# Reordering the edges of a gated cross-attention kernel: zeros, weight halves, biases, masks and context values

## What was changed

At the start all five pieces of products on zeros but one stand ahead of the first transposes. ScalarE and VectorE split the context and the first half of K before they empty those transposes; the second halves of K and q are split before the first exponentials and the first other jobs. The biases of batches 0 and 1 are added in pairs 0 and 2 of batch 1 instead of pair 2 of batch 0. In the last pair the input gate's product goes ahead of the values. Behind the last batch the cell's product of h comes first; then two of three context values, then the masks; the third context values go behind the latents' values, in another bank that VectorE empties. The second sum of squares goes behind the normalised key, and the second half of the values is cut by the first output.

```diff
@@ around0
+            if b == NB - 1 and c == 3:
+                return [("gi", b - 1)] if place == 0 else [("ot", b)]
...
@@ GpSimd
             pool.wait_ge(q_split, 1)
+            pool.wait_ge(wv_split, 1)
             pool.tensor_tensor(Wq0L[:, :, 256:512], half_of(raw_q, 1), W0H[:, 2, :, 256:512].bitcast(F), ALU.subtract).then_inc(q_split, 1)
@@ TensorE
             pe.wait_ge(zeroed, 1)
-            keep_busy(3)
-            for key, n in zip(BEFORE0, (3, 0, 1)):
+            keep_busy(5)
+            for key in BEFORE0:
                 beside(key)
-                keep_busy(n)
+            keep_busy(1)
             score0(0)
...
-                dst = (bank[6], bank[6], bank[4])[i][:, i % 2 * I1:(i % 2 + 1) * I1]
+                dst = (bank[6], bank[6], bank[7])[i][:, i % 2 * I1:(i % 2 + 1) * I1]
...
-            pe.wait_ge(mask_set, 3)
-            mask_to(2)
-            mask_to(3)
-            context_values(0)
             pe.wait_ge(celld, NB + 1)
             for k in range(KD):
                 m = pe.matmul(hx, cell2[:, NB % 2, k, :], WF[:, UO_, k, :], start=False, stop=k == KD - 1)
             m.then_inc(hx_done, 1)
+            context_values(0)
             context_values(1)
-            context_values(2)
-            keep_warm(1, bank[5])
+            pe.wait_ge(mask_set, 3)
+            mask_to(2)
+            mask_to(3)
...
             of_latents(bank[5], 2 * I1).then_inc(vd, 1)
+            context_values(2)
             for h in range(H1):
                 pe.wait_ge(expd1, h + 1)
                 if h == 1:
                     pe.wait_ge(v_a, 1)
+                if h == 3:
+                    pe.wait_ge(vc_v, 1)
...
-            values1(0)
-            values1(1)
+            pe.wait_ge(pt1_v, 1)
+            pe.wait_ge(pt1_a, 1)
+            values1(0, range(4))
+            pe.wait_ge(pt1_a, 2)
+            pe.wait_ge(pt1_v, 2)
+            values1(1, range(2))
             out1(0)
+            values1(1, range(2, 4))
             out1(1)
             keep_warm(3, bank[6])
@@ ScalarE
-            beside(BEFORE0[0])
             act.wait_ge(ld_ct[0], 16)
             high(cTs[0][:, 0, :, :], cT[:, 0, :, :])
             high_half(0, raw_k, 0, ld_wk)
+            beside(BEFORE0[0])
             high_half(2, raw_q, 0, ld_wq)
...
             act.wait_ge(init, 4)
+            high_half(0, raw_k, 1, ld_wk)
+            high_half(2, raw_q, 1, ld_wq)
             for g in range(AHEAD):
                 exps(g)
             for key in FIRST0:
                 beside(key)
-            high_half(0, raw_k, 1, ld_wk)
-            high_half(2, raw_q, 1, ld_wq)
...
-            act.wait_ge(vcd, 3)
-            copy(V1[:, 2, :], bank[4][:, 0:I1]).then_inc(vc_a, 1)
@@ VectorE
-            beside(BEFORE0[0])
             low_part(cTs[1][:, 0, :, :], cT[:, 0, :, :], cTs[0][:, 0, :, :], 1, ct_split)
             low_half_k(0, 2)
+            beside(BEFORE0[0])
             low_half_q(0, 3)
...
             for g in range(AHEAD):
                 maximum(g)
+            low_half_k(1, 5)
             for key in FIRST0:
                 beside(key)
...
-                if p == 0:
-                    low_half_k(1, 5)
...
-                if c == 2 and b == 0:
-                    put_bias(0)
-                    put_bias(1)
+                if b == 1 and c in (0, 2):
+                    put_bias(c // 2)
...
-            for i in range(2):
+            def square_sums(i):
...
+            square_sums(0)
             dve.wait_ge(rqd, 1)
             dve.wait_ge(qkd, 1)
             dve.tensor_tensor(qkn[:, 0:I1].rearrange("p (h d) -> p h d", **heads), bank[4][0:S, 0:I1].rearrange("p (h d) -> p h d", **heads),
                               rq[:, 0:H1].unsqueeze(2).broadcast_to([S, H1, DH]), ALU.mult).then_inc(qknd, 1)
+            square_sums(1)
...
             dve.tensor_copy(PT1[0], PB1[0][:, 0:4 * S]).then_inc(pt1_v, 1)
+            dve.wait_ge(vcd, LT)
+            dve.tensor_copy(V1[:, 2, :], bank[7][:, 0:I1]).then_inc(vc_v, 1)
```

More of the change, by code:

```diff
@@ L232, in build @@
                  "cst", "crs", "cnd", "kss", "knd", "mask_set",
-                 "hx_done", "thd", "st2", "rs2", "z2d", "ztd", "zt_a", "zt_v", "qkd", "vd", "sqd", "qss", "rqd", "qknd", "qtd", "vcd", "vc_a",
+                 "hx_done", "thd", "st2", "rs2", "z2d", "ztd", "zt_a", "zt_v", "qkd", "vd", "sqd", "qss", "rqd", "qknd", "qtd", "vcd", "vc_a", "vc_v",
                  "qktd", "qt_a", "kt_a", "v_a", "scored1", "maxed1", "expd1", "ptd1", "pt1_a", "pt1_v", "pvd1", "ot_a", "wod1", "st3", "rs3", "y3d", "ytd", "yt_v", "yt_a",
@@ L240, in build @@
          scored, maxed, expd, ptd, pt_a, pt_v, pvd, recd, normed, oth, otl, celld, own_x, own_t, cst, crs, cnd, kss, knd, mask_set,
-         hx_done, thd, st2, rs2, z2d, ztd, zt_a, zt_v, qkd, vd, sqd, qss, rqd, qknd, qtd, vcd, vc_a, qktd, qt_a, kt_a, v_a,
+         hx_done, thd, st2, rs2, z2d, ztd, zt_a, zt_v, qkd, vd, sqd, qss, rqd, qknd, qtd, vcd, vc_a, vc_v, qktd, qt_a, kt_a, v_a,
          scored1, maxed1, expd1, ptd1, pt1_a, pt1_v, pvd1, ot_a, wod1, st3, rs3, y3d, ytd, yt_v, yt_a,
@@ L265, in around0 @@
                 keys.append(("ct", c))
+            if b == NB - 1 and c == 3:
+                return [("gi", b - 1)] if place == 0 else [("ot", b)]
             if place == 1 and b == NB - 1:
-                keys += [[("kv", 0)], [("kv", 1), ("kv", 2)], [], []][c]
+                keys += [[("kv", 0)], [("kv", 1), ("kv", 2)], []][c]
             return keys
@@ L752, in _ @@
             pt_wait(HEADS0 - 1)
-            pe.wait_ge(vc_a, 2)
+            pe.wait_ge(vc_a, 1)
             of_latents(bank[4], I1).then_inc(qkd, 1)
@@ L782, in _, with values1 @@
                 m.then_inc(ptd1, 1)
[L784 to L788, removed]
+            def values1(c, steps):
+                for i in steps:
+                    k = (128, 128, 128, S)[i]
                     for e in range(2):
```

## What the kernel has to compute

```python
# x: 8 x 100 x 256, context: 8 x 361 x 192
x = x + tanh(g_xattn[0]) * cross_attention(layernorm(x), ctx)          # 8 heads of 64
x = x + tanh(g_ffn[0]) * gated_recurrence(layernorm(x))                # c = f*c + i*g over the batches,
                                                                       # h = tanh(x Wo + c_final Uo + bo)
x = x + tanh(g_xattn[1]) * perceiver_attention(ctx, layernorm(x), mask) # 4 heads, q and k RMS-normalised,
                                                                       # keys: 361 of the context, 100 latents
x = x + tanh(g_ffn[1]) * moe(layernorm(x))                             # 32 experts, top 4, and a shared one
```

## Baseline

| what | value |
|---|---|
| time, median of 3 (range) | 305.37 us (305.37 to 306.21) |
| profiled execution, its span | 306.27 us, 304.5 us |
| TensorE busy | 283.8 us (93%) |
| VectorE, ScalarE, GpSimd busy | 170.5, 125.9, 54.9 us |
| chain that ended last | PE 81%, issue 6%, DVE 6%, ACT 3%, DMA 2% |

### Profiler output for the unedited kernel

How to read it: one execution, slowest core, us unless ns; L and a number is a source line. 1 busy time by engine, 2 the same in 40 slices (tenths; PEclk the granted TensorE clock), 3 DMA queues, 4 the chain that set the end, 5 groups by cost and what they waited for, 6 DMA issues and landing times.

```text
span 304.5 us, 5887 instructions; the slowest of 8 cores (298.5 to 304.5 us)
## 1 busy us (share of the span) xinstructions
PE 283.8 (93%) x2222; PEld 233.5 (77%) x2222; DVE 170.5 (56%) x412; ACT 125.9 (41%) x348; POOL 54.9 (18%) x73
## 2 busy tenths in 40 slices
PE   6688879999999999999999999998999789999996
PEld 2366557888888987998888788777865459999994
DVE  2637786754876766577564663445514644353543
ACT  1255455565465554556366454553323502101010
POOL 0137610400142220014040040027222100000000
PEclk9799998999999999999999999999999987999999
DMA  6993761001001001000000000000099998000000
GB/s 126 268 306 108 289 257 51 2 0 51 0 2 49 4 0 51 2 0 1 2 2 1 3 0 2 2 0 2 23 327 320 336 341 312 2 2 0 2 0 13
DMA packets 5189, 24.81 MB, mean 81 GB/s; under 512 B 821, under 2 KB 1250, under 8 KB 3882
## 3 DMA queue, kind: packets, MB, share of 16 engines
q1 hardware_dynamic: 5162, 24.44, 25.0%
HBM read 24.34 MB, written 0.10 MB: 80 GB/s over the span
## 4 chain that ended last, share of the span: by engine, by line
PE 81%; issue 6%; DVE 6%; ACT 3%; DMA 2%; POOL 1%; POOLq 0%; SPq 0%; ACTq 0%
PE bank L826 11%; PE bank L493 7%; PE bank L541 6%; PE bank L522 6%; PE bank L576 6%; PE bank L574 6%; PE bank L494 5%; PE bank L506 5%; PE bank L495 5%; PE bank L837 5%; DMA ident<-in_ident_in 2%; PE bank L613 2%; PE bank L612 2%; PE bank L601 1%; PE bank L602 1%
## 5 line engine op out<-in xcount | busy, mean ns | idle before, releaser
L878 ACT ACTIVATE P<-bank,nmax 100x361 f32<-100x361 f32 x64 | 35.5, 560 | 48.4 <-DVE nmax L1084 48.4
L368 POOL TENSOR_TENSOR RS<-MV,nhalf 100x1 f32<-100x1 f32 x18 | 10.3, 571 | 165.8 <-DVE MV L1045 158.0
L826 PEld LDWEIGHTS bank<-yT,w_raw 128*128 128x128 f32 x288 | 35.0, 200 | 0.5
L826 PE MATMUL bank<-yT,w_raw 128*128 128x100 f32 x288 | 35.0, 283 | 0.0
L1084 DVE TENSOR_REDUCE nmax<-bank 100x1 f32<-100x361 f32 x64 | 31.0, 526 | 6.0 <-PE bank L541 5.9
L1090 DVE COPY PTs<-bank 128x300 f32<-128x300 f32 x32 | 14.9, 467 | 27.5 <-PE bank L506 27.2
L1052 DVE TENSOR_TENSOR kT0L<-bank,kT0H 128x362 fp32r<-128x362 f32 x32 | 17.1, 534 | 20.9 <-ACT kT0H L858 20.8
L522 PE MATMUL bank<-PTs,v 128*64 128x100 f32 (+1 forms) x384 | 23.6, 257 | 4.8 <-DVE PTs L1090 2.7
L522 PEld LDWEIGHTS bank<-PTs,v 128*64 128x64 f32 (+1 forms) x384 | 17.7, 136 | 13.2 <-issue 12.4
L576 PE MATMUL bank<-cell,WF 128*128 128x100 f32 x168 | 25.6, 275 | 0.0
L574 PE MATMUL bank<-xT,WF 128*128 128x100 f32 x168 | 25.3, 273 | 0.2 <-DVE cell L1150 0.2
(11 more groups left out here) (218 smaller groups left out, 606.7 us busy)
## 6 DMA issues: line engine op xcount, KB each, us to landing
w_raw<-in_wmoe SPq DMA_DIRECT2D x9, 1536.0 KB, 22.4
cT<-in_ctx_t SPq DMA_DIRECT2D x8, 362.0 KB, 5.6
WF<-in_wffn SPq DMA_DIRECT2D x1, 2048.0 KB, 13.8
w_raw<-in_w SPq DMA_DIRECT2D x6, 256.0 KB, 8.1
Wlat<-in_wlat SPq DMA_DIRECT2D x1, 768.0 KB, 7.3
X<-in_x SPq DMA_DIRECT2D x1, 600.0 KB
w_raw<-in_wo SPq DMA_DIRECT2D x1, 512.0 KB, 5.9
Wctx<-in_wctx SPq DMA_DIRECT2D x1, 512.0 KB, 7.0
```

Of the source, the lines that this page charges most:

```text
L826: m = pe.matmul(dst[:, e * S:(e + 1) * S], w[:, at:at + 128], yT[:, k, :], start=k == 0, stop=k == KD - 1)
L878: act.activation(P[:, g % 3, 0:L], SBANK[g % AHEAD][0:S, 0:L], ACT.Exp, bias=nmax[:, g:g + 1], accum_out=esum[:, g:g + 1]).then_inc(expd, 1)
```

## Expected

TensorE, busy 93% of the span, bounds the kernel; gains come only from its waits or unneeded work. Credits of 1.8 (start), 1.5, 0.7, 1.8 and 1.2 sum to 7.0 us, about 6.4 kept: 299.0 us, range 295.6 to 303.0.

## Measured

Run time went down by 2.4%.

| | before | after |
|---|---|---|
| median (range) | 305.38 us, 4 runs (305.37 to 306.21) | 298.31 us, 4 runs (297.8 to 298.77) |
| ratio, 95% interval | | 0.9761 [0.9739, 0.9784] |
| profiled execution, span | 306.27 us, 304.5 us | 298.31 us, 296.5 us |
| TensorE busy | 283.8 us | 280.3 us |

The time fell by 7.07 us. The profiled executions show where, if each core's span is cut at the same operations. The first line is the mean of the 8 cores, the others are medians; "h" is ScalarE's tanh of h. An execution can be disturbed (most often one die at a granted clock of 0.80 to 0.87, up to 347 us): the medians and ratios of the experiments are those of the others, and of the profiled execution with the third context values put back, itself disturbed, only cores 0, 2 and 5, at a granted clock of 1.000, are read.

A forecast was written before the change was run, and what follows sets the result against it.

The forecast's parts named there:

- new waits: Whole kernel: some of the 7.0 us sum will come out as other waits, so about 6.4 us is kept.
- The cell's product of h, the last one of h, ahead of the masks and context values: Behind the last batch: masks (0.54 us) and first context values (1.25 us) stop preceding h's last product; 1.8 us.
- Input gate ahead of the last values, the later sum of squares, the cut of the values by the first output: At the end: gate activations (0.58 us) and second sum of squares (0.43 us) leave the path; with split values, 1.2 us.
- The products on zeros at the start: Start: 4.16 us of zeros behind the first transposes delay K's first product, whose operand is done earlier; 1.2 us credited.
- The earlier splits into high part and residual: Start: K's first-half residual is done earlier once ScalarE and VectorE no longer take the transposes first; some 0.6 us.
- The residual of the second half of K's weights out of the first pair of heads: First pair: 1.39 us on the path ahead of the next maxima moves into a hole; 1.5 us with its companion.
- The biases: Pair where TensorE stood 2.01 us for a VectorE copy: moving two biases gives 0.7 us, since they return in batch 1.
- a clock that the prediction had only as a danger at the start: Start: K and q begin at the lower clock, first exponentials are delayed, loss exceeds the end's gain; 307.0 us, slower 0.07.

The follow-up runs named there:

- The start alone: Kernel before with only zeros ahead of the transposes, halves of K and q split sooner, and GpSimd's two waits reordered: 304.75 us against 306.54, ratio 0.9936.
- the end's part alone: Kernel before with only last pair's input gate, h's product, masks, context values, sums of squares and cut of the values changed: 302.48 us against 306.54, ratio 0.9868.

## Afterwards

### Why the prediction was right in the time, and where its sum was wrong

The forecast was 299.0 us in a range of 295.6 to 303.0, and faster; measured were 298.31 us against 305.38, 0.9761 [0.9739, 0.9784]. The main cause of the gain is the new order behind the last batch: with that part alone the kernel took 302.48 us against 306.54, 0.9868 [0.9813, 0.9924], 4 of the 7 us. Some 2.5 us of that are waits that left the path, and 1.6 us are a higher granted clock in the experts. The start alone gave 0.9936 [0.9903, 0.9969] and the biases alone 0.9955 [0.9914, 0.9996]; the three multiply to 0.9761.

The prediction added six credits to 7.0 us and took off 0.6 us, unsourced, for new waits. One by one:

- **The cell's product of h, the last one of h, ahead of the masks and context values, forecast 1.8 us: right in mechanism, 1.6 us.** The product starts 0.04 us behind the cell (221.37 us, the cell done at 221.33) where it had started 1.66 us behind it (227.54 us, the cell done at 225.88).
- **Input gate ahead of the last values, the later sum of squares, the cut of the values by the first output, forecast 1.2 us together: 0.9 us, and differently made up.** From the last exponentials of the first attention to h the kernel won 2.48 us, so some 0.86 us beside h's product; from h to the second attention's exponentials it won 0.40 us on cores whose clock stayed up. The cut of the values was taken for a small gain and cost time on its own path: with the values in one piece the stretch to the last standardising was 9.90 us instead of 10.13.
- **The products on zeros at the start, forecast 1.2 us: wrong step.** These products fill TensorE's waits. The prediction took the distance from the last operand of K's first product, the residual (the low part of a split) of the first half of K's weights, done at 13.69 us, to that product's place on the chain (14.89 us) for what the zeros cost. The timeline has the product's start at 14.33 us on that core, 0.64 us behind the operand, and on core 1 at 11.71 us, 0.15 us behind it (11.56). Of the 24 cores of three kernels with the zeros in the old place, 17 have this 0.15 us, with the three pieces of zeros in front taking 2.7 to 2.9 us; on the other 7, among them the core that the prediction read, the same zeros took 4.3 to 5.3 us and the product came 0.5 to 1.2 us behind its operand. So its price was that of cores with slow zeros. With the zeros alone moved the kernel took 306.68 us against 306.69, 1.0011 [0.9975, 1.0047]: a wait of 3.10 us for the residual stood in their place on one core, the transposes began later behind the longer row of zeros, and TensorE's clock fell on 6 of 8 cores. An operation on the chain is not worth its length if the next releaser ends just behind it.
- **The earlier splits into high part and residual, forecast 0.6 us at the start: mis-sized.** Over the traces of three kernels with zeros and splits in the old order (24 cores) and of three with both in the new (24 cores: the kernel after, the start alone, the values in one piece), the residual of K's first half was done at 12.09 and 10.66 us in the mean, and the first exponentials came at 17.68 and 16.41 us; with the zeros alone moved they came at 19.04. So the start won some 1.3 us against 1.8 forecast, and the zeros' move by itself lost time there: by difference the splits carry the whole gain. The splits were not run without the zeros' move, and the 1.57 us between the two profiled executions holds some luck, since the three old-order traces lie between 17.12 and 18.23 us.
- **The residual of the second half of K's weights out of the first pair of heads, forecast 1.5 us: 1.14 us, and 0.25 us of it given back in the next pairs.** The residual takes 1.41 us in its new place too, where GpSimd computes at the same time; the first half's, of the same shape, takes 0.42 us with GpSimd idle. What it held up changed from the maxima to the next residual (TensorE waits 1.21 us for that one, 0.47 us before). The Trainium skill, page "SBUF — State Buffer", section "SBUF: two separate sides", says that a VectorE operation with two inputs in SBUF and a GpSimd operation that reads SBUF share a port pair by an exclusive lock, and that the one that comes second waits for the whole instruction of the other; the 0.42 and 1.41 us of this case agree.
- **The biases, forecast 0.7 us: 0.56 us.** With them alone moved, the pair of heads that held them was 0.92 us shorter, and the four pairs of the next batch, in which they now stand, were 0.36 us longer. Not forecast: between pairs 3 and 8 (counted from the start, four to a batch) the granted clock fell on 19 of 32 cores of four kernels with the biases in the old place and on 3 of 24 cores of three kernels with them in the new; what that is worth in time no run separates from the rest.
- **Not forecast: 1.62 us in the experts.** Before, the granted clock fell to its lower level for some 3 us of the experts' first products, on all 8 cores, behind two waits of TensorE of 0.88 and 0.43 us; after, behind waits of 0.35 and 0.43 us, it fell on none. The cut of the values does this: with the values in one piece the clock fell again on six of eight cores (44.1 us from first product to last gated activation against 42.56). The likely way, seen in the waits and not tested by itself, is that the filling products behind the cut end later, so that the wait behind them is shorter. That the stage is reached earlier is not the reason: with the end's part alone it is reached later than in the kernel after and still keeps the clock. But the cut is not the only thing that decides: without it the clock also stayed up on 3 of 8 cores with the start alone changed and on 3 of 8 with the biases alone. The Trainium skill, page "TensorE: Matmul & The Clock Gate", section "What's actually happening", says that the clock has two states and that activity releases the lower one; the stretches at 1.00 and 0.50 agree.

So the total was close partly by luck, because two errors met: the credited terms gave about 5.4 of their 7.0 us (7.07 less the experts' 1.62), and a clock that the prediction had only as a danger at the start came out as a gain at the end.

What stays open: how much of the 7 us the cut of the values is worth. Its traces say 1.6 us less in the experts on most cores and 0.23 us more before them, but the kernel with the values in one piece took 0.9728 [0.9655, 0.98] of the kernel before, not more than the 0.9761 with the cut. The clock falls at other places too (between pairs 3 and 8, and after also behind h), on other cores in each execution, and the slowest core decides.

### What to carry to other kernels

Before crediting a filler or any link of the chain with its length, look up when the next operand of the same instruction is done: what can be won is that distance, as the 3.10 us wait in place of the zeros shows. Look it up on several cores, since one core can have been at the lower clock just there. In a serial tail, put the product that the chain waits for ahead of all work that only has to be done sometime, and use that work where TensorE waits anyway. Products that fill a wait are best where they end just before the next true one starts; in this case a few tenths of a microsecond there went with about 1.6 us of lower clock behind it, on most cores.

### What the runs showed of the hardware that was not expected

- The clock's fall comes late: before, TensorE's waits were at 247.9 to 249.9 us on core 0 and the granted clock fell only in the stretch from 251 us on, in the midst of the experts' products. It cost 1.62 us there.
- One wait more or less did not make the fall certain. With the values uncut, the wait before the last transposes was 0.89 us both on core 0, where the clock fell, and on core 1, where it did not, of the same execution.
- A fall can move instead of going away. With the old end (the kernel before, and the start, the biases or the zeros alone changed) the clock never fell between h and the second attention's exponentials, and between those and the experts it fell on 8 of 32 cores; with the new end (the kernel after, the end alone, and the values in one piece) it fell behind h on 7 of 24 cores, some 1.3 us each, and behind the exponentials on none.
- A load asked for earlier need not land much earlier: on the slowest cores the output weights were asked for at 18.80 us instead of 27.45 and landed 13.5 us behind their issue instead of 5.9, so some 1 us earlier, and the work behind them on GpSimd became a wait of VectorE on two of eight cores.
